# One-hots of an adjacency matrix compared as bf16 pairs, with edge columns interleaved

### What is the reference?

```python
agg = jax.ops.segment_sum(msg[dst], src, num_segments=n)         # layer 0
h_self = jax.ops.segment_sum(h[src], dst, num_segments=n)        # layer 2
messages = jax.ops.segment_sum(msg_e, edge_dst, num_segments=n)  # layer 3
```

### What does the change do?

Both fields become bf16, in the first half of the room they had, and the numbers are copied once to an SBUF row `steps` in bf16, each number twice. A one-hot now lies as (pair of edge columns, number, edge of the pair), so that the innermost two elements of the output, of the numbers and of the fields are adjacent bf16 values. TensorE reads the columns of one edge with a step of two elements. The eviction of the fields by ScalarE writes bf16 through the new views.

```diff
-        fw1 = big[:, o:o + GRP]
-        fw2 = big[:, o + GRP:o + 2 * GRP]
+        fw1 = big[:, o:o + GRP // 2].bitcast(BF16)
+        fw2 = big[:, o + GRP:o + GRP + GRP // 2].bitcast(BF16)
...
-        bkey = [v_[:, 0:HALF * KEYS].rearrange("p (g k) -> p g k", k=KEYS) for v_ in bhots]
-        blo = [v_[:, HALF * KEYS:HALF * (KEYS + P)].rearrange("p (g s) -> p g s", s=P) for v_ in bhots]
+        bkey = [v_[:, 0:HALF * KEYS].rearrange("p (g k e) -> p g k e", k=KEYS, e=2) for v_ in bhots]
+        blo = [v_[:, HALF * KEYS:HALF * (KEYS + P)].rearrange("p (g s e) -> p g s e", s=P, e=2) for v_ in bhots]
...
+        steps = big[:, o + GRP // 2:o + GRP // 2 + KEYS].bitcast(BF16).rearrange("p (k e) -> p k e", e=2)
...
             def adjacency():
 
+                chain(v.tensor_copy(steps, along(c_("iota", 0, KEYS), 2)))
                 with dve.Fori(0, NB) as b:
                     for h in range(2):
                         dve.wait_ge(S["b_ps"], b * (2 * SETS) + (h + 1) * SETS)
                         at_ = b * GLO + h * HALF
-                        v.tensor_tensor(bkey[h], over(iota_ps[:, 0:KEYS], HALF),
-                                        along(fw1[:, bass.ds(at_, HALF)], KEYS), ALU.is_equal)
-                        v.tensor_tensor(blo[h], over(iota_ps[:, 0:P], HALF),
-                                        along(fw2[:, bass.ds(at_, HALF)], P), ALU.is_equal).then_inc(S["b_hot"], 1)
+                        for to, f, n in ((bkey[h], fw1, KEYS), (blo[h], fw2, P)):
+                            number = steps[:, 0:n, :].unsqueeze(1).to_broadcast([P, HALF // 2, n, 2])
+                            field = f[:, bass.ds(at_, HALF)].rearrange("p (g e) -> p g e", e=2).unsqueeze(2)\
+                                .to_broadcast([P, HALF // 2, n, 2])
+                            ins = v.tensor_tensor(to, number, field, ALU.is_equal)
+                        ins.then_inc(S["b_hot"], 1)
...
-                                ins = m.matmul(ps[:, at_:at_ + KEYS], blo[h][:, s_ * SETG + j, :],
-                                               bkey[h][:, s_ * SETG + j, :], start=True, stop=True)
+                                g, e = divmod(s_ * SETG + j, 2)
+                                ins = m.matmul(ps[:, at_:at_ + KEYS], blo[h][:, g, :, e], bkey[h][:, g, :, e],
+                                               start=True, stop=True)
```

More of the change, by code:

```diff
@@ L362, in gnn_kernel @@
         one_ps = ps[:, MCOL + 2 * P:MCOL + 2 * P + 1]
+        steps = big[:, o + GRP // 2:o + GRP // 2 + KEYS].bitcast(BF16).rearrange("p (k e) -> p k e", e=2)
+        assert KEYS <= GRP // 2
         hi_ps = ps[:, 2048:2048 + EC]
```

### What does the profiler show before the change?

The page is one execution under the profiler, slowest core; times in us unless marked ns, Lnnn a source line. Parts: engine busy times, 40 slices in busy tenths (PEclk is TensorE's granted clock), DMA queues, the critical chain, the costliest instruction groups (busy, mean ns, idle before and its releaser), DMA issues.

```text
span 4691.6 us, 65287 instructions
## 1 busy us (share of the span) xinstructions
PE 3125.8 (67%) x17801; PEld 2173.9 (46%) x17841; DVE 2733.2 (58%) x5955; ACT 1218.5 (26%) x2532; POOL 1785.3 (38%) x1964
## 2 busy tenths in 40 slices
PE   0011355556799686567777777778719997399985
PEld 0011233333344676456666666665415555355543
DVE  8998899993000897566666666665570003610036
ACT  0001355550000443144444444443210001100023
POOL 3777777777600000077777777760000000000000
PEclk9999855558999998777787877778859998699998
DMA  4333477779999674022222222240006661156610
GB/s 118 90 112 87 149 241 252 251 247 248 263 201 196 181 199 117 29 77 77 74 75 75 74 76 74 75 67 20 8 27 213 198 199 62 68 185 199 202 51 20
DMA packets 674627, 607.61 MB, mean 130 GB/s; under 512 B 347482, under 2 KB 611839, under 8 KB 668040
## 3 DMA queue, kind: packets, MB, share of 16 engines
q1 hardware_dynamic: 284804, 303.11, 22.0%
q10 hardware_dynamic: 317828, 158.22, 12.8%
q0 software_dynamic: 71936, 145.53, 11.3%
HBM read 370.25 MB, written 159.44 MB: 113 GB/s over the span
## 4 chain that ended last, share of the span: by engine, by line
PE 44%; DVE 31%; issue 13%; DMA 4%; DVEq 4%; ACT 2%; POOL 0%; ACTq 0%; SPq 0%; POOLq 0%
PE ps L1814 17%; PE ps L1960 8%; PE ps L1848 6%; DMA att<-atab 4%; DVE arena L900 4%; DVE big L900 3%; DVE arena L1137 3%; PE ps L1895 2%; PE ps L1939 2%; PE ps L1712 2%; DVE arena L822 2%; PE ps L1720 2%; DVE big L775 1%; PE ps L1705 1%; DVE sc L1153 1%
## 5 line engine op out<-in xcount | busy, mean ns | idle before, releaser
L601 POOL DMA_INDIRECT arena<-ky_table,idx x590 | 578.2, 980 | 927.9 <-issue 889.6
L654 POOL DMA_INDIRECT payload<-arena,sidx x830 | 808.8, 974 | 248.1 <-issue 187.0
L1814 PE MATMUL ps<-arena 128*128 128x385 bf16 (+1 forms) x2450 | 422.5, 328 | 56.3 <-DVE st L1344 32.4
L1848 PE MATMUL ps<-att,arena 128*128 128x512 bf16 (+1 forms) x1872 | 402.8, 373 | 58.3 <-DMA att<-atab 55.0
L1814 PE MATMUL ps<-arena,big 128*128 128x385 bf16 (+1 forms) x2352 | 402.7, 326 | 0.0
L1179 DVE TENSOR_TENSOR big<-big,ps 128x193 f32 x792 | 281.9, 356 | 187.6 <-PE ps L1960 92.6
L1407 ACT ACTIVATE att<-ps 128x784 bf16<-128x784 f32 x392 | 301.5, 821 | 249.9 <-PE ps L1800 249.9
L1960 PE MATMUL ps<-arena 128*128 128x193 f32 x1180 | 360.4, 455 | 1.5 <-DVE big L1179 1.5
L1407 ACT ACTIVATE arena<-ps 128x1280 f32<-128x1280 bf16 (+3 forms) x215 | 173.7, 819 | 711.9 <-PE ps L2101 443.4
L1814 PEld LDWEIGHTS ps<-arena 128*128 128x128 bf16 x2450 | 239.6, 98 | 223.3 <-issue 36.9
L601 POOL DMA_INDIRECT big<-ky_table,idx x290 | 279.1, 963 | 94.2 <-issue 80.7
(11 more groups left out here) (310 smaller groups left out, 4845.6 us busy)
## 6 DMA issues: line engine op xcount, KB each, us to landing
arena<-atab SPq DMA_DIRECT2D x98, 800.0 KB, 4.4
atab<-att ACTq DMA_DIRECT2D x49, 1568.0 KB, 5.9
big<-atab SPq DMA_DIRECT2D x98, 768.0 KB, 4.3
arena<-payload SPq DMA_DIRECT2D x88, 655.0 KB, 4.5
arena<-in_edge_attr SPq DMA_DIRECT2D x83, 640.0 KB, 5.0
payload<-arena,sidx POOLq DMA_INDIRECT x831, 4.7
arena<-ky_table,idx POOLq DMA_INDIRECT x590, 2.6
ky_table<-arena SPq DMA_DIRECT2D x7, 672.0 KB, 3.5
```

What stands on the lines that cost most here:

```text
L601: pool.indirect_dma_start(out=to, out_offset=None, in_=table, in_offset=bass.IndirectOffsetOnAxis(ap=idx[:, k:k + 1], axis=0)).then_inc(s_ ...
L654: pool.indirect_dma_start(out=payload, out_offset=bass.IndirectOffsetOnAxis(ap=sidx[:, h * BT + k:h * BT + k + 1], axis=0), in_=ring[:, h ...
L1814: ins = m.matmul(ps[:, i * 512:i * 512 + w], pieces[i][q][:, h, :], hspw[:, k, 0:w], start=k == 0, stop=k == NB - 1)
L1848: ins = m.matmul(ps[:, lo:hi_], hsp[:, b, s_, :], turned[i % PB][:, lo:hi_], start=b == 0 and s_ == 0, stop=b == NB - 1 and s_ == 2)
```

### How fast was the old version?

| | |
|---|---|
| time, median of 3 (lowest to highest) | 4691.32 us (4690.16 to 4697.72) |
| profiled execution: its own time, its span | 4693.45 us, 4691.6 us |
| VectorE (DVE) busy | 2733.2 us, 58% |
| TensorE (PE) busy | 3125.8 us, 67% |
| GpSimd (POOL) busy | 1785.3 us, 38% |
| ScalarE (ACT) busy | 1218.5 us, 26% |
| chain that ended last | PE 44%, DVE 31%, issue 13%, DMA 4% |

### Did it help?

The kernel now needs 1.6% less time.

The changed kernel takes 4614.52 us (4608.9 to 4627.38, 4 runs) against 4694.04 us for the kernel before (now the median of 4 runs, where 4691.32 us was that of 3): a ratio of 0.9835, 95% interval 0.981 to 0.986. The profiled execution took 4608.9 us, its span is 4607.1 us, 84.5 us under the span of before.

A forecast was written before the change was run, and what follows sets the result against it. VectorE was taken to bound the adjacency stage; moving its pace to TensorE and ScalarE saves 98 x (5.56 - 3.7) = 180 us. Then 180 x 0.85 - 10 = about 143 us less gives 4548 us, range 4515 to 4605.

The forecast's parts named there:

- The sign: Whole kernel: faster, with chance 0.90, against 0.04 for the same and 0.06 for slower.
- the main mechanism: Adjacency stage: VectorE passes two 16-bit columns a step, so TensorE and ScalarE set the pace; 180 us less.
- the part of the gain that the next product gives back: Product after the adjacency stage: more time beside the scatter leaves 0.85 of the gain; denser writes cost 10 us more.
- The feared loss: Adjacency stage: TensorE reads a step of two at half rate, a half takes over 6 us, kernel 4745 us; slower 0.06.
- The 10 us set aside for denser writes: Adjacency stage: its denser writes, with DMA share 0.72 already, may cost 10 to 20 us; the sum took 10.
- the scatter runs on GpSimd at its own pace to about 1265 us: Scatter of payload rows on GpSimd: keeps its own pace to about 1265 us, so an earlier product spends longer beside it.
- beside the scatter the product is 15% slower: Product after the adjacency: 416 matmuls in 110 us beside the scatter, against 1151 in 260 us without it.

### Why was the prediction wrong?

The changed kernel is faster by 1.65%, 79.5 us between the medians; 143 us (4548 us, 4515 to 4605) were forecast, and the time lies some 10 us above that range. With differences under 2% counted as the same, this outcome had been given a chance of 0.04. The sign and the main mechanism were right, and one term of the sum, the part of the gain that the next product gives back, was taken at 37 us and measured 81.

*What made it faster: right.* The forecast was that VectorE would pass two 16-bit columns a step, fall from 5.69 to about 3.0 us a half block, and leave the stage to TensorE and ScalarE at 3.6 to 3.8 us, 180 us less. Measured: 1.80 + 1.22 = 3.0 us, and the stage went from 546.3 to 370.4 us, 3.78 us for each of 98 half blocks, 175.9 us less. This is the cause of the gain. The Trainium skill's page "VectorE: DVE Perf Modes", section "Mode 2×_1P", says that two 16-bit values fit one read when they lie next to each other; the trace agrees, 0.53 ns a column against 1.04, and it holds with an input repeated by a step of zero outside the pair and with one input in PSUM.

*The feared loss: absent.* TensorE reading one-hots with a step of two was named as the way to a slower kernel. Eight matmuls take 1.55 us with it and without it.

*What was mis-sized: the part of the gain that the next product gives back.* The forecast took 15% of the gain plus 10 us, 37 us. Measured: the product after the stage went from 464.2 to 545.2 us, 81 us, and TensorE's waits in it for the transposed matrix from 55.0 to 111.3 us. With the scatter and its loads cut to 2 of 128 rows the product takes 422 us in the old kernel and 412 in the new one, TensorE's waits for the matrix fall to 22.1 and 14.6 us, and the new kernel is ahead by 174.3 us. So all of the loss comes from the traffic alongside: the time in which the product has the scatter beside it grew from 198 to 510 us, by 312 us and not by the 180 that the forecast took. The 10 us set aside for denser writes did not show as a longer stage. Two steps of the forecast failed:

- That the scatter runs on GpSimd at its own pace to about 1265 us. It does not. Its last instruction starts at 1408.3 us in place of 1263.1, 145 us later; of these the trace puts 88 us on longer scatters (896.6 us busy against 808.8), 32 on longer casts and copies of GpSimd (68.3 against 36.1) and 24 on waits for the loads that feed the scatter (33.3 against 9.0). In the old stage one scatter costs 960 ns; in the new one 1405 ns on average, since both inputs of VectorE now lie in SBUF and GpSimd waits for VectorE's instructions to end. With the numbers moved back to PSUM, and all else of the change kept, a scatter costs 960 ns again, the scatter ends at 1307.7 us, the product takes 528.1 us and the ratio falls from 0.9835 to 0.9777, some 27 us. With the old f32 kernel's numbers moved to SBUF, and nothing else changed, a scatter costs 2561 ns and the kernel takes 4823.81 us, where the old kernel on the same chip takes 4711.24. The Trainium skill's page "SBUF — State Buffer", section "Who interferes with whom", says that a VectorE instruction with two inputs in SBUF contends with a GpSimd instruction that reads SBUF; these two runs agree, though only GpSimd was held: VectorE's instruction took 3413 ns against 3410. The same section of that page infers that such an instruction does not stall the DMAs that GpSimd issues; here it did, and the measurement decides.
- That beside the scatter the product is 15% slower. Too little. With the traffic cut the product takes 412 to 422 us. Old: 198 us of it beside the scatter (1067 to 1265) cost 42 us, 0.21 for each (by 422). New: 510 us (899 to 1409) cost 123 to 133, 0.24 to 0.26 for each. Numbers in PSUM: 412 us (897 to 1309) cost 106 to 116, 0.26 to 0.28 for each. The 15% came from one stretch of 110 us, and that was a mild one: it has 3.9 weight loads of TensorE a us (426 in 110), the new kernel from 917 to 1417 us only 3.6 (1811 in 500). That is why mending the scatter's pace alone brings back only 17 of the product's 81 us. The other 64 stay with a scatter at its old 960 ns: the product starts 170 us earlier, into traffic that is still there, and the scatter ends 45 us later than in the old kernel, for it waits 52.1 us for its loads in place of 9.0.

*A small term that was not in the sum.* The fields are now evicted by ScalarE as bf16, into places 32 elements apart. The eight evictions of 392 elements keep ScalarE busy for 13.8 us in place of 6.1 (count | busy us, mean ns | idle before; before and then after):

```profile
L1407 ACT ACTIVATE big<-ps 128x392 f32<-128x392 f32 x8 | 6.1, 857 | 12.5 <-PE ps L1783 12.5
```

```profile
L1412 ACT ACTIVATE big<-ps 128x392 bf16<-128x392 f32 x8 | 13.8, 2167 | 11.4 <-PE ps L1788 11.4
```

From the first to the end of the last they take 13.85 us in place of 7.2, and that is most of the 7.9 us by which the first one-hot starts later.

What stays open is whether the traffic could be moved out of the product's way, which no run shows, and whether the scatter or its loads cost the product more.

### What carries over to other kernels?

Price a faster engine by what its instructions read as well as by how long they run: moving the second input of a busy VectorE loop from PSUM to SBUF can slow the DMAs that GpSimd issues (here from 960 ns to 1405, and to 2561 where VectorE never paused), while a bf16 row in PSUM keeps VectorE at two columns a step. When a stage shrinks, what ran beside it does not; list the transfers that then fall on the next stage, and price the overlap by how long that stage takes with and without them.

### What did the runs show of the hardware that was not expected?

- An indirect DMA and a cast of GpSimd are held by a VectorE instruction at one column a step, as soon as both its inputs lie in SBUF: from 960 to 2561 ns and from 189 to 3378 ns on average. VectorE's own time did not change (3410 and 3413 ns).
- VectorE passes two bf16 columns a step with one input in PSUM, 1792 ns for 3136 columns, as with both in SBUF (1796).
- ScalarE, in a row of evictions out of PSUM, writes 392 bf16 elements at a step of 32 elements every 1.73 us (13.85 / 8), and 392 f32 elements at the same step every 0.77 us (1.54 / 2).
